# Computing the gate and up products of five FFN units during attention, and keeping them raw in SBUF

## The chip, the core and the metric

The kernel runs on one core of a Trainium2 chip. The metric is the device time in microseconds of one execution. A core has TensorE (PE in the profile: matrix products; PEld are its weight loads), VectorE (DVE), ScalarE (ACT), GpSimd (POOL) and SyncE (SP, which issues DMAs here). Each engine works through its own instructions in order; they wait for one another by semaphores.

## The reference

A two-block "sandwich" on x of 2048 tokens by 256 features:

```python
x = x + layernorm(attention(layernorm(x), Wq, bq, Wk, bk, Wv, bv, Wo))   # causal, 16 heads of 16, 4 key heads, bf16
x = x + layernorm(ffn0(layernorm(x), W1, W2, W3))    # silu(x W1^T) * (x W3^T), Walsh-Hadamard over 1024, W2^T; f32
x = x + layernorm(decay_mix(layernorm(x)))           # 256 x 256 matrix of decays, plus bias
x = x + layernorm(moe(layernorm(x)))                 # 8 experts, all computed, weights from a router
```

The change concerns the attention and the gate (x W1^T) and up (x W3^T) products of ffn0.

## The kernel before

The tokens are cut into four blocks (`NB`) of 512 (`B`, four tiles of 128).

**Attention** (`attention_plan`, run by the functions with `stage1` in their names) is a list of items in one order; every engine takes from it the items that it has a part in. There are 16 stages s: query block s // 4 with key group s % 4. A stage has 5, 13, 21 or 30 "turns", one for each exponential tile. An item ("max", s, i) computes scores of a stage into one of three PSUM score buffers (`pair`, two banks each) on TensorE (L1039), and VectorE reduces them to row maxima (L833). An item ("exp", s, i) computes scores again with the maximum folded in (L1058), and ScalarE takes the exponential (L920). ("pv", ...) are the products with the values (L1079), which gather in one bank (`o_ps`). Maxima run a stage ahead of the exponentials; both kinds share the three score buffers in turn, so TensorE must wait for the reader of three items ago.

Everything else that TensorE makes in this part, transpositions of queries, keys, outputs, output projections ("aT", "y"), Hadamard products ("w2T", L1117), goes through the one bank `misc`, in a fixed order: `misc_turn` waits until all items before it are copied out (semaphore `misc_drained`). `BESIDE` says at which turn of a stage these items and the layernorm items stand. A layernorm is ("ln_stats", (what, b)) on VectorE, a root on GpSimd (L701), ("ln_apply", ...) and, for "post", ("x1", b), the residual sum: "post" normalises the attention's output of block b (on GpSimd, L617 and L621, sum L636), "ffn" the input of ffn0. ("x1T", 0) transposes block 0's normalised input, VectorE copies it to `X[0]` (L814). ("prep13", j) splits a quarter of W1 and W3 into a high and a low part on GpSimd.

**The FFNs** (`ffn_plan`, functions with `stage2`): ffn0 has eight units of 128 hidden features a block, so units 0 to 7 are block 0. ("gu", n) on TensorE is eight products of 512 columns (L1619, L1620): gate and up, two feature halves, high and low weights. Then, each on another engine: silu on ScalarE (L1322), product with up on VectorE (L1418), high part on ScalarE (a copy, L1294), low part on GpSimd (L1248); ("down", n) on TensorE takes both (L1586 to L1590), two units behind gu. The order on every engine is gu(n), down(n-2), gu(n+1), and so on; `HALVES` says behind which half unit the chains of other work stand. The last attention block's projection, layernorm and residual (`LAST_BLOCK`) are among these: halves 0, 2, 4, 5, 9, 10, 13, and the gate on the residuals at half 17. The input of block 1 is made at halves 5, 5 and 10, the first split of expert weights stands at half 8. Gate and up use `pair[n % 2]`, down accumulates in `pair[2]`.

The second FFN follows in the same manner, with three products in place of two (L1625 to L1627).

## Time and profile before

| | |
|---|---|
| median of three runs | 837.5 us (835.71 to 839.66) |
| the profiled execution | 838.52 us |
| its span, first to last instruction | 836.7 us |
| granted TensorE clock, mean | 0.976 of full speed |
| PE busy | 748.5 us (89%) |
| DVE busy | 602.2 us (72%) |
| ACT busy | 510.3 us (61%) |
| POOL busy | 420.9 us (50%) |

A share is the time in which an engine had an instruction under way. Products overlap in TensorE, so its busy time is not the sum of what they occupy; how often they start says that. The granted clock is 1.0 at 2.4 GHz and 0.5 at 1.2 GHz.

### The profile page before, as it was taken

To read this page: it belongs to the slowest core of one execution; us is meant where nothing else is said; L and a number is where in the kernel's file an instruction comes from. 1 tells how busy PE (TensorE), PEld (TensorE's weight loads), DVE (VectorE), ACT (ScalarE), POOL (GpSimd) and SP (SyncE) were. 2 spreads that over 40 slices of the span, in tenths; PEclk is the share of its full clock that TensorE was granted. 3 is DMA by queue.
4 is the path that set the end of the run, shared out by engine and by line. 5 is a ranking of instruction groups with operands and counts; after the bars stand their busy time and mean duration, and the time that the engine had idled before them with its cause. 6 is when DMAs were issued, how large, how long until landed. Compare 5 with 4: busy or idle time off the path is not lost.

```text
span 836.7 us, 14270 instructions
## 1 busy us (share of the span) xinstructions
PE 748.5 (89%) x5375; PEld 481.2 (58%) x5375; DVE 602.2 (72%) x1059; ACT 510.3 (61%) x684; POOL 420.9 (50%) x496
## 2 busy tenths in 40 slices
PE   5776887888888999898899999899999999999995
PEld 2443343333333333233368887687888788878885
DVE  6889999999898999999466577857846644561223
ACT  2654998788888988788944556445443434343332
POOL 4352363434133222340875675667667466756663
PEclk9879999999999999899999999999999999999998
DMA  4001003000020000010000001311110020003000
GB/s 112 2 2 26 2 1 102 2 1 27 2 76 1 2 1 1 2 51 2 1 13 14 25 26 51 135 44 50 43 60 26 0 102 1 26 1 101 1 26 26
DMA packets 20164, 24.83 MB, mean 30 GB/s; under 512 B 3168, under 2 KB 18528, under 8 KB 19072
## 3 DMA queue, kind: packets, MB, share of 16 engines
q1 hardware_dynamic: 20096, 23.91, 9.2%
q8 instruction: 44, 0.72, 0.3%
q14 instruction: 24, 0.20, 0.1%
HBM read 20.17 MB, written 2.16 MB: 27 GB/s over the span
## 4 chain that ended last, share of the span: by engine, by line
PE 60%; DVE 25%; ACT 8%; issue 4%; POOL 3%; DMA 0%; DVEq 0%; ACTq 0%; POOLq 0%
DVE pmax L833 18%; PE pair L1625 7%; PE pair L1626 7%; PE pair L1627 7%; ACT pexp L920 5%; PE pair L1039 4%; PE pair L1590 4%; PE pair L1586 4%; PE pair L1587 4%; PE pair L1058 4%; PE pair L1619 3%; PE pair L1620 3%; PE tail L1079 2%; PE tail L1658 1%; PE tail L1017 1%
## 5 line engine op out<-in xcount | busy, mean ns | idle before, releaser
L833 DVE TENSOR_REDUCE pmax<-pair 128x2 f32<-128x1024 f32 (+3 forms) x296 | 307.6, 1090 | 25.1 <-PE pair L1039 12.9
L920 ACT ACTIVATE pexp<-pair 128x1024 bf16<-128x1024 f32 (+1 forms) x276 | 273.8, 1012 | 48.8 <-PE pair L1058 21.9
L1418 DVE TENSOR_TENSOR act<-act,pair 128x512 f32<-128x512 f32 x96 | 65.9, 687 | 145.4 <-ACT act L1322 144.8
L1248 POOL TENSOR_TENSOR hid<-act,hid 128x512 fp32r<-128x512 f32 x96 | 125.4, 1308 | 83.8 <-ACT hid L1294 83.7
L1294 ACT ACTIVATE hid<-act 128x512 fp32r<-128x512 f32 x96 | 60.5, 630 | 130.9 <-POOL act L1277 107.5
L1058 PE MATMUL pair<-qmt,kz 64*128 64x512 bf16 (+3 forms) x640 | 114.8, 359 | 25.7 <-DVE pmax L833 20.1
L1039 PE MATMUL pair<-kz,qt 64*128 64x512 bf16 (+3 forms) x640 | 115.8, 365 | 21.4 <-ACT pexp L920 10.5
L662 POOL CAST qtok<-negm 128x16 bf16<-128x16 f32 (+1 forms) x20 | 4.8, 240 | 217.3 <-DVE negm L846 203.9
L1277 POOL TENSOR_TENSOR act<-act,wb 128x512 f32<-128x512 f32 x62 | 81.9, 1322 | 42.9 <-DVE act L1418 42.7
L1322 ACT ACTIVATE act<-pair 128x512 f32<-128x512 f32 x96 | 57.0, 594 | 59.4 <-PE pair L1627 34.8
L1058 PEld LDWEIGHTS pair<-qmt,kz 64*128 64x128 bf16 x640 | 34.4, 93 | 89.0 <-issue 79.0
L1079 PE MATMUL tail<-pexp,v 128*32 128x512 bf16 (+3 forms) x640 | 80.2, 364 | 5.3 <-ACT pexp L920 3.5
L1039 PEld LDWEIGHTS pair<-kz,qt 64*128 64x128 bf16 x640 | 32.5, 96 | 67.4 <-ACT pexp L920 48.1
L1619 PE MATMUL pair<-X,w 128*128 128x512 f32 x128 | 51.4, 402 | 0.1
L1079 PEld LDWEIGHTS tail<-pexp,v 128*32 128x32 bf16 x640 | 20.6, 93 | 52.7 <-issue 37.8
L1625 PE MATMUL pair<-X,wgate 128*128 128x512 f32 x128 | 50.9, 397 | 0.0
L1620 PE MATMUL pair<-X,w 128*128 128x512 f32 x128 | 50.4, 394 | 0.0
L1626 PE MATMUL pair<-X,wgate 128*128 128x512 f32 x128 | 50.0, 391 | 0.0
L1627 PE MATMUL pair<-X,wgate 128*128 128x512 f32 x128 | 49.9, 390 | 0.0
L1625 PE MATMUL pair<-X,wup 128*128 128x512 f32 x128 | 49.8, 389 | 0.0
L1627 PE MATMUL pair<-X,wup 128*128 128x512 f32 x128 | 49.8, 389 | 0.0
L1626 PE MATMUL pair<-X,wup 128*128 128x512 f32 x128 | 49.8, 389 | 0.0
(226 smaller groups left out, 1464.6 us busy)
## 6 DMA issues: line engine op xcount, KB each, us to landing
wb<-router_rows SPq DMA_DIRECT2D x8, 1024.0 KB, 4.7
stage<-in_wg SPq DMA_DIRECT2D x8, 256.0 KB, 2.8
stage<-in_wu SPq DMA_DIRECT2D x8, 256.0 KB, 3.1
...
```

The source lines that it names most:

```text
L833: ins = nc.vector.tensor_reduce(pmax[s % 2][:, R * t + pr:R * t + pr + 3:2, c], ps[:, :, at:at + w], AX.X, ALU.max)
L920: nc.scalar.activation(pexp[n % PEXP][:, :, 0:w], pair[score_no[it] % 3][:, :, 0:w], ACT.Exp, scale=DH ** -0.5).then_inc(S["exp_done"], 1)
L1039: m = mm(ps[:, j, at:at + w], qt[s % 2][rows, P * t:P * (t + 1)], kz[rows, g, pr, B * c:B * c + w], start=True, stop=not diag)
L1058: m = mm(ps[:, j, at:at + B - c0], kz[rows, g, pr, P * kt:P * (kt + 1)], qmt[n % 2][rows, c0:B], start=True, stop=not diag)
L1079: m = mm(o_ps[HP * r:HP * (r + 1), c0:B], v[:, kt, HP * g:HP * (g + 1)], pexp[n % PEXP][:, i, at:at + B - c0], start=(kt == 0), stop=(kt = ...
L1248: g.tensor_tensor(hid[n % 3][1][:], act_s[n % 3][:], hid[n % 3][0][:].bitcast(F32), ALU.subtract).then_inc(S["lo_done"], 1)
L1277: g.tensor_tensor(act_s[n % 3][:], act_s[n % 3][:], wb[e // 4][:, e % 4, :], ALU.mult).then_inc(S["scaled"], 1)
L1619: mm(ps, whi, x, start=(c == 0), stop=False)
L1620: m = mm(ps, wlo, x, start=False, stop=(c == KC - 1))
L1625: mm(ps, whi, xhi, start=(c == 0), stop=False)
L1626: mm(ps, whi, xlo, start=False, stop=False)
L1627: m = mm(ps, wlo, xhi, start=False, stop=(c == KC - 1))
```

## The change

Units 1, 3, 5, 6 and 7 of block 0 get their gate and up products in stages 10 to 14 of the attention. Each unit has two pieces (gate, up); a piece is four products into `misc`, two at one turn (`early_c0`) and two at the next (`early`). ScalarE copies the piece as float32 into SBUF that is unused then (`early_gu`: rows of `x23`, for unit 7 `yT`). In the FFN, TensorE skips these units' "gu"; silu and VectorE's product read the pieces from SBUF. For this, block 0's chain moves ahead: statistics, normalisation and residual of its attention output from stage 14 to stage 7, the statistics and normalisation of its FFN input from stage 15 to 9, the latter's arithmetic from VectorE to GpSimd, its transposition from stage 15 to 10, the copy from VectorE to ScalarE, into a tile of its own (`X_first`).

```diff
     12: [(1, ("hadamard", 1)), (14, ("decay", 0))],
     13: [(1, ("decay", 1)), (5, ("w2T", 1, 0)), (7, ("w2lo", 1, 0)), (9, ("w2T", 1, 1)), (11, ("w2lo", 1, 1)),
          (14, ("decay", 2))],
-    14: [(1, ("ln_stats", ("post", 0))), (3, ("ln_apply", ("post", 0))), (3, ("x1", 0)), (16, ("decay", 3))],
-    15: [(12, ("ln_stats", ("ffn", 0))), (14, ("ln_apply", ("ffn", 0))), (13, ("ln_stats", ("post", 1))),
+    14: [(16, ("decay", 3))],
+    15: [(13, ("ln_stats", ("post", 1))),
          (15, ("ln_apply", ("post", 1))), (15, ("x1", 1)), (16, ("ln_stats", ("post", 2))),
-         (18, ("ln_apply", ("post", 2))), (18, ("x1", 2)), (18, ("x1T", 0))],
+         (18, ("ln_apply", ("post", 2))), (18, ("x1", 2))],
+}
+
+
+EARLY_UNITS = (1, 3, 5, 6, 7)
+EARLY_AT = {
+    1: ((10, 10), (10, 14)),
+    3: ((11, 4), (11, 7)),
+    5: ((12, 10), (12, 16)),
+    6: ((13, 14), (13, 18)),
+    7: ((14, 10), (14, 20)),
+}
+NORMED_EARLY = {
+    7: [(2, ("ln_stats", ("post", 0))), (4, ("ln_apply", ("post", 0))), (8, ("x1", 0))],
+    9: [(3, ("ln_stats", ("ffn", 0))), (5, ("ln_apply", ("ffn", 0)))],
+    10: [(4, ("x1T", 0))],
 }
 
 
...
             at(base, ("xT", nb))
             for t in range(TB):
                 at(turns[t], ("qkv", nb, t))
-        for i, it in BESIDE.get(s, ()):
+        for i, it in BESIDE.get(s, []) + NORMED_EARLY.get(s, []):
             at(i, it)
+        for n_, places in EARLY_AT.items():
+            for m, (stage, turn) in enumerate(places):
+                if stage == s:
+                    at(turn, ("early_c0", n_, m))
+                    at(turn + 1, ("early", n_, m))
         for i in range(n):
             plan += side.get(i, [])
             u, iu = units.index((s, i // size)), i % size
...
                         ins = nc.gpsimd.tensor_scalar(ybf[:, t, :], ybf[:, t, :], rsb[:, k % 3, t:t + 1], None,
                                                       ALU.mult)
                     link(ins)
+                elif it == ("ln_apply", ("ffn", 0)):
+                    k = lnb[("ln_stats", it[1])]
+                    pool.wait_ge(S["misc_full"], misc_no[("xT", NB - 1)] + 1)
+                    pool.wait_ge(S["rs_ready"], rs_no[it] + 1)
+                    for t in range(TB):
+                        ins = nc.gpsimd.tensor_scalar(xn[:, t, :], x1[:, t, :], mvb[:, k % 3, t, 0:1], None,
+                                                      ALU.subtract)
+                    link(ins)
+                    for t in range(TB):
+                        ins = nc.gpsimd.tensor_scalar(xn[:, t, :], xn[:, t, :], rsb[:, k % 3, t:t + 1], None, ALU.mult)
+                    ins.then_inc(S["xn_ready"], 1)
                 elif it[0] == "ln_tile":
                     b, t = it[1:]
                     k = lnb[("ln_stats", ("in", b))]
...
                     dve.wait_ge(S["pv_done"], pv_of[exp_no[last_exp[s]]] + 1)
                     dve.wait_ge(S["misc_full"], misc_no[("oT", s - 2)] + 1)
                     nc.vector.tensor_copy(osb[s % 2][:], o_ps).then_inc(S["o_evac"], 1)
-                elif it in COPIES_BY_DVE:
-                    dve.wait_ge(S["misc_full"], misc_no[it] + 1)
-                    nc.vector.tensor_copy(X[0][:], misc_bf).then_inc(S["misc_drained"], 1)
                 elif it == ("kT", 0, 0):
                     dve.wait_ge(S["misc_full"], misc_no[it] + 1)
                     for pr in range(2):
...
                         act.wait_ge(S["misc_full"], misc_no[("oT", s - 2)] + 1)
                     cp(osb[s % 2][:], o_ps).then_inc(S["o_evac"], 1)
                 elif kind == "x1T":
-                    cp(X[0][:], misc_bf).then_inc(S["misc_drained"], 1)
+                    cp(X_first, misc_bf).then_inc(S["misc_drained"], 1)
+                elif kind == "early":
+                    cp(early_gu(it[1])[it[2]], misc).then_inc(S["misc_drained"], 1)
                 elif kind == "aT":
                     if it[1]:
                         act.wait_ge(S["misc_full"], misc_no[("y", it[1] - 1, 1)] + 1)
...
                             m = nc.tensor.transpose(misc_bf[:, c, P * t:P * (t + 1)], xn[:, t, P * c:P * (c + 1)],
                                                     ident_b[:])
                     m.then_inc(S["misc_full"], 1)
+                elif kind in ("early_c0", "early"):
+                    n, m_ = it[1:]
+                    c = int(kind == "early")
+                    pe.wait_ge(S["misc_drained"], misc_no[("x1T", 0)] + 1)
+                    pe.wait_ge(S["prep13_done"], KC * (m_ + 1))
+                    whi, wlo = (w[:, c, P * n:P * (n + 1)] for w in w13[m_])
+                    mm(misc, whi, X_first[:, c, :], start=(c == 0), stop=False)
+                    m = mm(misc, wlo, X_first[:, c, :], start=False, stop=(c == KC - 1))
+                    if c:
+                        m.then_inc(S["misc_full"], 1)
                 elif kind == "w2T":
                     h, q = it[1:]
                     pe.wait_ge(S["butter_done"], h + 1)
...
         hid = [[sb(r3, f"hid{j}_{i}", [P, B], F32R) for i in range(2)] for j in range(3)]
         X = [X0] + [sb(r3, f"X{i}", [P, KC, B], F32R) for i in range(1, 6)]
         wgu = [[sb(r3, f"w{m}_{i}", [P, E, KC, F1], F32R) for i in range(2)] for m in ("gate", "up")]
+        with ExitStack() as r4:
+            X_first = sb(r4, "X_first", [P, KC, B], F32R)[:]
         tok = sb(r3, "tok", [P, TB, D], F32)
         yT = sb(r3, "yT", [P, KC, B], F32)
         acc_tok = acc[:, :, :].rearrange("p h (t d) -> p (h t) d", d=D)
         LAST_Z = ("z", NB - 1)
         x23 = sb(r3, "x23", [P, NT, D], F32)
+
+        in_rows = lambda n: X_first if n == 0 else X[n % 2][:]
+
+        def early_gu(n):
+
+            i = EARLY_UNITS.index(n)
+            if i < NB:
+                both = x23[:, TB * i:TB * i + TB, :].rearrange("p t d -> p (t d)")
+                return [both[:, 0:B], both[:, B:2 * B]]
+            return [yT[:, 0, :], yT[:, 1, :]]
+
+        gus = lambda n: n - sum(u < n for u in EARLY_UNITS)
         wT = sb(r3, "wT", [E, B], F32)
 
         router = dtmp[:].rearrange("p t d -> p (t d)").bitcast(F32)
...
                     n = it[1]
                     if n:
                         high(n - 1)
-                    act.wait_ge(S["gu_full"], n + 1)
+                    if n in EARLY_UNITS:
+                        act.wait_ge(S["misc_drained"], misc_no[("early", n, 0)] + 1)
+                    else:
+                        act.wait_ge(S["gu_full"], gus(n) + 1)
                     if n >= 3:
                         act.wait_ge(S["lo_done"], n - 2)
-                    nc.scalar.activation(act_s[n % 3][:], pair[n % 2][:, 0, :], ACT.Silu).then_inc(S["silu_done"], 1)
+                    gate = early_gu(n)[0] if n in EARLY_UNITS else pair[n % 2][:, 0, :]
+                    nc.scalar.activation(act_s[n % 3][:], gate, ACT.Silu).then_inc(S["silu_done"], 1)
                 elif it == ("down", NU - 2):
                     high(NU - 1)
                 elif kind == "x1T":
                     b = it[1]
                     if b >= 2:
-                        act.wait_ge(S["gu_full"], C0 * (b - 1))
+                        act.wait_ge(S["gu_full"], gus(C0 * (b - 1)))
                     cp(X[b % 2][:], back_bf).then_inc(S["back_drained"], 1)
                 elif kind == "x2T":
                     cp(X[2][:], tail[:]).then_inc(S["x_hi"], 1)
                 elif kind == "x3T":
                     b = it[1]
                     if b:
-                        act.wait_ge(S["gu_full"], NU0 + UB * (b - 1))
+                        act.wait_ge(S["gu_full"], gus(NU0 + UB * (b - 1)))
                     cp(x3_parts(b)[0][:], tail[:]).then_inc(S["x_hi"], 1)
                 elif kind == "lf" and it[1][0] in BY_SCALAR:
                     what, b = it[1]
...
                     pe.wait_ge(S["misc_drained"], n_misc)
                 elif kind in ("x1T", "yT", "x2T", "mix", "x3T", "route", "routeT", "wT", "yT2") and back_no[it]:
                     pe.wait_ge(S["back_drained"], back_no[it])
-                if kind == "gu":
+                if kind == "gu" and it[1] not in EARLY_UNITS:
                     n = it[1]
                     first_ffn, b, u, last = unit(n)
                     if n == 0:
```

Waits on `gu_full` elsewhere count with `gus` in the same way.

## Rows read from the trace of the kernel before

**Rows 1.** Chain that ended last, by line, from the page.

```profile
DVE pmax L833 18%; PE pair L1625 7%; PE pair L1626 7%; PE pair L1627 7%; ACT pexp L920 5%; PE pair L1039 4%; PE pair L1590 4%; PE pair L1586 4%; PE pair L1587 4%; PE pair L1058 4%; PE pair L1619 3%; PE pair L1620 3%; PE tail L1079 2%; PE tail L1658 1%; PE tail L1017 1%
```

**Rows 2.** Stretch, length; busy (x) of PE, PEld, DVE, ACT, POOL; granted clock; DMA.

```profile
136.30:162.50 26.20, 20.59 (x206) 8.50 (x206) 25.13 (x27) 17.58 (x23) 7.20 (x8) 0.93 0.17 58
162.50:189.90 27.40, 22.29 (x236) 9.59 (x234) 25.19 (x27) 24.03 (x27) 14.31 (x28) 1.00 0.01 2
189.90:215.20 25.30, 21.55 (x220) 8.81 (x220) 25.02 (x27) 22.42 (x24) 11.10 (x10) 1.00 0.07 22
215.20:243.10 27.90, 23.47 (x236) 9.69 (x236) 25.22 (x27) 24.25 (x26) 3.80 (x5) 0.94 0.16 39
243.10:267.80 24.70, 19.93 (x192) 7.85 (x192) 19.69 (x22) 22.45 (x27) 9.36 (x10) 1.00 0.08 23
267.80:305.20 37.40, 34.58 (x292) 13.10 (x292) 35.23 (x37) 32.91 (x38) 12.05 (x37) 1.00 0.01 1
305.20:343.00 37.80, 34.97 (x278) 12.52 (x276) 36.14 (x39) 32.13 (x36) 8.05 (x18) 1.00 0.01 2
343.00:382.40 39.40, 34.91 (x270) 12.02 (x268) 37.33 (x48) 30.98 (x34) 16.53 (x22) 0.91 0.09 28
...
415.00:450.40 35.40, 33.58 (x158) 26.57 (x157) 22.49 (x61) 17.09 (x27) 25.38 (x24) 0.95 0.05 16
450.40:519.90 69.50, 69.50 (x351) 57.16 (x350) 45.55 (x119) 41.05 (x69) 44.61 (x45) 1.00 0.11 31
```

**Rows 3.** Costliest groups, from the page (busy, mean ns of one | idle before).

```profile
L920 ACT ACTIVATE pexp<-pair 128x1024 bf16<-128x1024 f32 (+1 forms) x276 | 273.8, 1012 | 48.8 <-PE pair L1058 21.9
L1418 DVE TENSOR_TENSOR act<-act,pair 128x512 f32<-128x512 f32 x96 | 65.9, 687 | 145.4 <-ACT act L1322 144.8
L1248 POOL TENSOR_TENSOR hid<-act,hid 128x512 fp32r<-128x512 f32 x96 | 125.4, 1308 | 83.8 <-ACT hid L1294 83.7
L1294 ACT ACTIVATE hid<-act 128x512 fp32r<-128x512 f32 x96 | 60.5, 630 | 130.9 <-POOL act L1277 107.5
...
L1322 ACT ACTIVATE act<-pair 128x512 f32<-128x512 f32 x96 | 57.0, 594 | 59.4 <-PE pair L1627 34.8
```

**Rows 4.** Timeline of stage 12 (start, length, engine, line).

```profile
285.71 7.05 DVE L833 TENSOR_REDUCE pmax<-pair 128x2 f32<-128x1024 f32 x6 [0.19 <-PE pair L1039]
...
289.51 0.39 PE L1058 MATMUL pair<-qmt,kz 64*128 64x512 bf16 x2
...
289.89 0.39 PE L1039 MATMUL pair<-kz,qt 64*128 64x512 bf16 x2
...
290.21 0.39 PE L1079 MATMUL tail<-pexp,v 128*32 128x512 bf16 x2
...
290.64 0.39 PE L1058 MATMUL pair<-qmt,kz 64*128 64x512 bf16 x2
```

**Rows 5.** Timeline of the FFN's head.

```profile
423.68 2.49 POOL L1248 TENSOR_TENSOR hid<-act,hid 128x512 fp32r<-128x512 f32 x2
...
424.99 0.97 PE L1590 MATMUL pair<-hid,w 128*128 128x512 f32 x2 [1.82 <-POOL hid L1248]
...
430.82 0.39 PE L1619 MATMUL pair<-X,w 128*128 128x512 f32 x1
...
432.63 0.39 PE L1586 MATMUL pair<-hid,w 128*128 128x512 f32 x1
```

**Rows 6.** Timeline of VectorE in stage 14: one block's statistics, first and last of four rows.

```profile
344.67 1.39 DVE L742 BATCH_NORM_STATS2 bn<-ybf 128x6 f32<-128x256 bf16 x4
...
346.71 0.17 DVE L748 TENSOR_SCALAR veb<-mvb 128x4 bf16<-128x4 bf16 x1
```

**Rows 7.** Tile ybf, GpSimd's instructions from 340 us (duration ns min/median/max).

```profile
L617 POOL TENSOR_SCALAR ybf<-ybf,mvb x12: 922/922/935, 349.9 to 416.4; 128x256 bf16<-128x256 bf16 x12
...
L636 POOL TENSOR_TENSOR x<-x,ybf x3: 2117/2119/2151, 357.4 to 421.1; 128x1024 bf16<-128x1024 bf16 x3
```

**Rows 8.** VectorE's subtraction of two SBUF tiles, line L1503, same columns.

```profile
L1503 DVE TENSOR_TENSOR wd<-stage,wd x8: 678/1096/1777, 532.9 to 600.6; 128x512 fp32r<-128x512 f32 x8
```

27 lines of the change are left out of this document (16 added, 11 removed).

## The prediction

> **What bounds the kernel now.** I read the chain of work that ended last first. It names two engines for the attention and one for what follows: VectorE's row maxima (L833) have 18% of the span, most of the rest is TensorE: scores and value products, then the FFN's [rows 1]. The busy time by stretch then shows where each rules [rows 2]. I cut the span at the first exponential of each attention stage: stage 7 begins at 136.3 us, 9 at 189.9, 10 at 215.2, 11 at 243.1, 12 at 267.8, 13 at 305.2, 14 at 343.0, 15 at 382.4; the attention ends at 415. In stages 7 to 10 and 12 to 14 VectorE is busy for all but 0.3 to 2.7 us; in stage 11 ScalarE is (22.45 of 24.70). From 415.0 on TensorE is: 33.58 of 35.40 in block 0's FFN, then 69.50 of 69.50. So a product removed behind 415 gives back its whole time, if what feeds TensorE keeps up. One put into the attention costs what it delays VectorE or ScalarE.
>
> How tight the attention is can be seen in one cycle of stage 12 [rows 4]. The maxima run back to back (7.05 us for six, 1.18 each). Exponential's scores start at 289.51, maximum's scores at 289.89, the value products at 290.21, the next scores at 290.64. A stream of 512 columns occupies TensorE about 0.23 us (worked out below), so some 0.15 us are free before the maximum's scores and 0.2 us before the next ones. "Busy" counts 0.39 us a product; it overstates TensorE's load, and the price of a product must come from start to start.
>
> **What is removed.** Unit 4 of the FFN starts its eight gate and up products at 430.82 and its successor on TensorE starts at 432.63 [rows 5]: 1.81 us for 8, 0.226 each. (The mean duration of 0.39 would give 15.6 us for the 40 products; that is latency, not occupancy.) Five units are 5 x 1.81 = 9.05 us. Behind 415 they also covered something, so I walked the new order from the same rows.
>
> **The head of the FFN, step by step.** ScalarE's silu takes 0.59, VectorE's product 0.69, ScalarE's copy (high part) 0.63, GpSimd's subtraction (low part) 1.31 [rows 3]; with about 0.1 us at each hand-over a unit's silu to its high part is 2.2 us, and ScalarE runs these chains one after the other, with its other work between. Down products need 6 x 0.226 = 1.36 us. Block 0's down products of unit 7 end at 450.4 now. In the new order: gate and up 0 at 415.0 to 416.9; the last block's transposition waits until 419.3, since unit 1 no longer fills that time (1.9 us lost); unit 2 to 421.5; down 0 and 1 with the two output projections to 425.0; unit 4 to 426.8; down 2 to 428.2. Here VectorE's layernorm of block 1, queued between its products for units 2 and 3, holds product 3 until about 429. Down 3 ends near 431.5. Then GpSimd's split of the first expert's weights (2 x 1.3) and its root for block 3 stand ahead of low part 4: down 4 waits about 3.5 us and ends near 437.1. Down 5, unit 8, down 6, unit 9, down 7 follow at TensorE's pace, to 444.8. The gate on block 3's residual is met (VectorE adds it near 438.6, TensorE asks at 441.6). That is 5.6 us earlier. It contains a gain: the statistics of block 0 (2.2 us [rows 6]) stand no longer ahead of those of block 1 on VectorE, so GpSimd ends its two late normalisations that much earlier, and low part 0, at 423.68 now, with 1.82 us of TensorE waiting [rows 5], begins near 421.5.
>
> One doubt: VectorE's product for the early units reads gate and up from SBUF. No such form stands in the trace with these operands; the nearest is VectorE's subtraction of two SBUF tiles of this size, which took 678 to 1777 ns, median 1096 [rows 8], against 687 with a PSUM operand [rows 3]. One or two of the five lie on the path: 0.4 each, at most 1.1. I take 0.6, so the head gains 5.0; bounds 3 (two waits of 1.1, and a clock drop as at 425) and 9.05 + 1.82 = 10.9 (every wait hidden). The Trainium skill (SBUF — State Buffer, Who interferes with whom) says that a VectorE instruction with two SBUF inputs contends with a GpSimd instruction that reads SBUF. By this rule the longer of those durations are waits for GpSimd, and the low part beside each product makes them likely here; it is rival 3.
>
> From 450 to 520 TensorE has no gap [rows 2], so the gain is carried.
>
> **What the attention gets.** Ten pieces, each four products of 512 columns (0.9 us of TensorE, in two halves before neighbouring exponentials) and a ScalarE copy from PSUM of 0.59, as silu's [rows 3]; and block 0's transposition with a ScalarE copy of 1,024 columns, about an exponential's 1.02 [rows 3]. They all pass through the one spare PSUM bank, as key and output transpositions do. The price comes from stages that differ by such items: stage 9 has none beyond the regular ones, and VectorE is idle 25.30 - 25.02 = 0.28 us. Stages 8 and 12 have three (one transposition, two projections): 2.21 and 2.17. Stage 13 has two (the Hadamard products): 1.66. That is 0.64, 0.63 and 0.69 us an item [rows 2], though their TensorE and ScalarE times differ. I take 0.65 for each of 11: 7.2 us. Bounds: 0.25 (a half of 0.45 fills a free slot of 0.2, ScalarE's copy falls into its slack [rows 4]) and 0.9 (all of TensorE's time delays the ring of three score buffers): 2.8 and 9.9.
>
> **Moved work.** Statistics on VectorE take 344.67 to 346.88 = 2.2 us with their small casts [rows 6]. Block 0's residual statistics go from stage 14 to 7, both bound by VectorE: nothing. Block 0's FFN statistics go from stage 15 behind the last maximum, where VectorE is not needed, into stage 9: +2.2. Its normalisation leaves VectorE for GpSimd: 8 x 0.92 = 7.4 us [rows 7], in stage 9, behind one weight split and ahead of the next (11.10 busy of 25.30 now [rows 2], about 19.5 then with its root). In stage 7 (7.20 busy of 26.20) GpSimd gets 7.4 for block 0's attention output and 2.1 for the residual [rows 7]. Behind either stands its turn for the negated maxima; should it be late there, the exponentials of the next stage wait. The room left says it isn't. No DMA moves; SyncE's loads wait for splits that stay in time. ScalarE takes block 0's copy over.
> Stage 14 took 39.40 us with VectorE idle 2.07, with no extra item: 1.8 over stage 9. The granted clock was 0.91 in it, and TensorE had been kept waiting by those statistics. I count this drop as gone: -1.8. A new one in stage 7 (0.93 already) or 9 would cost the same; none in the sum.
>
> **Sum.** 7.2 + 2.2 - 1.8 = +7.6 in the attention, -5.0 behind it: +2.6. The profiled execution took 838.5 us (span 836.7 and 1.8 around it), 1.0 above the median of 837.5; the sum gives 841.1 for it, 840.1 for the median. I say 840.
>
> **Rivals.** (1) *Hidden pieces, faster.* Free slots of TensorE take the halves: 2.8 + 2.2 - 1.8 = +3.2, and the head of the FFN gains 9: -5.8, 832. For it: TensorE's real occupancy in the cycle is some 0.7 of 1.18 us. Against it: the score buffers' round trip is as long as two maxima, and the stages with extra items show their price. It needs less than 0.3 us of VectorE idle a piece. (2) *Price in full, slower.* A piece costs its 0.9 us of TensorE, 9.9 + 2.2, the stage 14 drop moves to stage 7 or 9 (0), and the starved head gets a clock drop (gain 3.3): +8.8, 846. For it: between 417 and 437 TensorE waits about 7.5 us in my walk, and the granted clock of 0.95 between 415.0 and 450.4 [rows 2] went with far less. It decides from 0.8 us a piece. (3) *Shared operands at the head.* Every early product takes 1.1 to 1.8 us, GpSimd's low parts slip as well: four on the path at 0.4 to 1.1 leave a gain of about 3: +4.6, 842. (4) *Stage 7 or 9 late:* GpSimd misses its turn, or a clock drop: +1.8 each; it only shifts the others, and is in the range.
>
> **Numbers.** Chances: forecast 0.43 (own range 837 to 843), rival 1 0.22, rival 2 0.25, rival 3 0.10. A change within 0.5% (833.3 to 841.7) can't be told from none here. Faster 0.22; same 0.45 (most of the forecast, a little of 1 and 3); slower 0.33. Range 831 to 847, which leaves out the ends of rivals 1 and 2.
>
> **What would show it.** Right: stage 9 lasts 27.5 us; stages 10, 12 and 13 are longer by 1 to 2 us each, 14 shorter by about 2.5; the attention ends near 422.5; the down products of unit 7 end near 452.5 (30 us behind it, not 35.4); GpSimd or ScalarE ahead of TensorE in the waits of that stretch. Wrong: maxima that stay back to back in stages 12 and 13 (rival 1), a half clock in stage 7, 9 or behind the attention (rival 2), products over 1 us at L1418's successor (rival 3). A step I would have missed is a queue: a copy of a raw piece that holds up ScalarE's exponentials, or the spare bank being late for the maxima's transposition.

## The result, and the profile after

The changed kernel takes 850.05 us, median of 4 runs (848.50 to 851.25), against 837.25 for the kernel before on the same chip, median of 4 (835.71 to 839.66): ratio 1.0149, interval 1.0133 to 1.0165. It is 1.5% slower. The forecast was 840, with a range of 831 to 847; rival 2 gave 846. The profiled execution took 851.25 us, with a span of 849.4.

The granted clock and the busy time by stretch, cut as in [rows 2]: stages 7 to 15, then the head of the FFN (from gate and up 0 to the end of block 0's down products), then the rest. Columns: start and end, length; busy time (and instructions) of PE, PEld, DVE, ACT, POOL; granted clock; DMA share and GB/s.

```profile
138.00:168.10 30.10, 21.35 (x206) 8.51 (x206) 28.81 (x38) 17.60 (x22) 17.60 (x18) 0.89 0.19 58
168.10:195.50 27.40, 22.29 (x236) 9.63 (x234) 25.19 (x27) 24.04 (x27) 14.31 (x28) 1.00 0.00 1
195.50:224.20 28.70, 23.30 (x220) 8.88 (x220) 27.49 (x38) 22.52 (x24) 19.42 (x19) 0.88 0.06 19
224.20:253.90 29.70, 25.00 (x252) 11.03 (x252) 25.70 (x27) 25.90 (x29) 3.79 (x5) 1.00 0.15 36
253.90:280.70 26.80, 22.45 (x201) 8.90 (x200) 19.78 (x22) 23.50 (x29) 9.37 (x10) 1.00 0.07 21
280.70:320.10 39.40, 36.27 (x300) 13.98 (x300) 35.69 (x37) 33.81 (x41) 12.10 (x37) 1.00 0.01 1
320.10:360.90 40.80, 36.60 (x286) 13.25 (x284) 36.62 (x39) 32.99 (x39) 8.01 (x18) 1.00 0.00 1
360.90:398.90 38.00, 34.64 (x278) 12.62 (x276) 35.39 (x37) 31.62 (x36) 6.12 (x12) 1.00 0.09 28
398.90:430.90 32.00, 25.84 (x208) 9.03 (x206) 19.00 (x41) 28.60 (x31) 15.25 (x17) 1.00 0.00 1
430.90:463.00 32.10, 25.69 (x118) 18.96 (x117) 23.02 (x61) 16.70 (x27) 23.33 (x22) 0.95 0.05 17
463.00:532.50 69.50, 69.50 (x351) 57.13 (x350) 46.63 (x118) 41.04 (x69) 45.30 (x46) 1.00 0.10 31
```

Against [rows 2] stages 10 to 13 are 1.8 to 3.0 us longer each, though VectorE is busy only 0.1 to 0.5 us more in them and ScalarE 0.9 to 1.7 (stage 12: 35.69 against 35.23 and 33.81 against 32.91, in 39.40 against 37.40). Stages 7 and 9 are longer by 3.9 and 3.4, and both have a granted clock below 0.9; stage 14 has lost its drop (1.00 against 0.91). In the head, TensorE is busy 25.69 of 32.10 against 33.58 of 35.40. The last row carries 69.50 us as before.

To a hundredth, from the starts of the first exponentials: stages 7 to 15 last 30.11, 27.45, 28.69, 29.71, 26.72, 39.39, 40.81, 38.01 and 31.79, where they were 26.17, 27.45, 25.30, 27.90, 24.63, 37.43, 37.84, 39.35 and 32.35. Stage 7 starts 1.7 us later (137.98; nothing ahead of it was changed, and executions of these kernels differ there, from 135.6 to 138.0). So the attention ends at 430.7 instead of 414.7, that is 15.9 later, and the head takes 32.4 instead of 35.6, to the copy of block 0's sum: -3.2. Together +12.7, the whole difference of the spans.

The chain that ended last, by line (maxima L861, exponentials L948, attention scores L1071 and L1090, value products L1111, FFN gate and up L1682 and L1683, down L1649 to L1653, the second FFN's products L1688 to L1690):

```profile
DVE pmax L861 13%; ACT pexp L948 7%; PE pair L1688 7%; PE pair L1689 7%; PE pair L1690 7%; PE pair L1071 5%; PE pair L1090 4%; PE pair L1653 4%; PE pair L1649 4%; PE pair L1650 4%; PE tail L1111 3%; PE pair L1682 2%; PE pair L1683 2%; PE tail L1721 1%; DVE act L1481 1%
```

The maxima have 13% of the chain where they had 18% [rows 1]. The reader is to see that what gates the attention has moved away from VectorE: its maxima run back to back less often, with 35.8 us of idle time ahead of them in all where the kernel before had 25.1.

A half of a piece in stage 14, on TensorE (start, length):

```profile
385.47 0.50 PE L1151 MATMUL tail<-X_first,w 128*128 128x512 f32 x1
385.81 0.40 PE L1152 MATMUL tail<-X_first,w 128*128 128x512 f32 x1
386.13 0.39 PE L1090 MATMUL pair<-qmt,kz 64*128 64x512 bf16 x2
```

From the first start to the start of the next attention product it is 0.66 us, for two products. The same pair takes 0.45 in the FFN, at the rate of [rows 5]. All 20 halves show 0.66 or 0.67. The attention's own stream has a step of 0.31 to 0.32 too, between scores and value products, both bf16 (289.89 to 290.21 in [rows 4]); so 0.23 is the pace of products of one kind, and in these rows a change of kind costs about 0.1, also where the type stays.

Stage 7, VectorE, GpSimd and TensorE:

```profile
141.88 1.39 DVE L773 BATCH_NORM_STATS2 bn<-ybf 128x6 f32<-128x256 bf16 x4
143.08 2.34 POOL L709 TENSOR_TENSOR w<-stage,w 128x1024 fp32r<-128x1024 f32 x1
143.72 1.72 DVE L778 CAST mvb<-mv 128x8 bf16<-128x8 f32 x1
146.83 0.61 PE L1071 MATMUL pair<-kz,qt 64*128 64x512 bf16 x2 [4.11 <-DVE pmax L861]
```

A cast of 128x8, 0.17 us where GpSimd subtracts nothing, took 1.72: it ended at 145.44, and GpSimd's subtraction of weights at 145.42. (The head has another, 1.18 us long, that ended 0.02 after GpSimd's subtraction of L1346, and the kernel before has two, of 1.29 and 1.19.) VectorE's queue stood, TensorE waited 4.11 us for a score buffer, and then ran at half clock (1.2 GHz) for 6.8 us, from 146.4; the kernel before has 3.4 us of it in this stage. The Trainium skill (SBUF — State Buffer, Who interferes with whom) says that a cast of VectorE can take the ports it shares with GpSimd, and that whoever issues first holds them for the whole instruction; the two ends agree.

The waits of the head of the FFN (engine, line, releaser: sum, times, longest):

```profile
ACT hid L1350 <- DVE act L1481: 12.8, 7, 3.4
DVE act L1481 <- ACT act L1382: 11.4, 6, 6.1
PEld pair L1653 <- POOL hid L1304: 5.9, 4, 4.3
PE pair L1653 <- POOL hid L1304: 4.0, 2, 3.8
```

The chain from silu (L1382) over product (L1481), high part (L1350) and low part (L1304) to down (L1653) is what TensorE waits for now. ScalarE makes the high part of a unit before the silu of the next, so silu, product and high part run one unit after the other: ScalarE waited 12.8 us for VectorE's products, and they 11.4 for silu. No run changed this order. Rows of the chain, and what stands between (L789 normalises block 1's FFN input):

```profile
435.62 2.02 DVE L1481 TENSOR_TENSOR act<-act,x 128x512 f32<-128x512 f32 x1 [0.59 <-ACT act L1382]
443.02 1.68 DVE L789 TENSOR_SCALAR xn<-dtmp,rsb 128x256 bf16<-128x256 bf16 x4
444.63 0.68 DVE L1481 TENSOR_TENSOR act<-act,x 128x512 f32<-128x512 f32 x1
451.76 2.50 POOL L1304 TENSOR_TENSOR hid<-act,hid 128x512 fp32r<-128x512 f32 x2
453.07 0.77 PE L1653 MATMUL pair<-hid,w 128*128 128x512 f32 x2 [3.81 <-POOL hid L1304]
```

GpSimd's low part of unit 3 and then its split (447.56 to 450.09) and its root for block 3 (450.39 to 451.78) come ahead of low part 4, whose high part was ready at 448.0, and down 4 waits 3.81 us; TensorE then runs at half clock for 3.4 us, from 453.6, as the kernel before does from 425.3.

### The profile page after: what moved, and what is told of

It reads as the page before. It is cut to its first block, busy times and chain, and to the rows that moved or that the text cites. A ratio compares the mean times of both kernels' runs of the same rounds, so it can differ in the third digit from the quotient of the medians.

```text
span 849.4 us, 14305 instructions
## 1 busy us (share of the span) xinstructions
PE 752.5 (89%) x5375; PEld 478.4 (56%) x5375; DVE 604.6 (71%) x1050; ACT 515.6 (61%) x695; POOL 429.1 (51%) x504
## 4 chain that ended last, share of the span: by engine, by line
PE 61%; DVE 21%; ACT 10%; issue 5%; POOL 1%; DMA 0%; ACTq 0%; DVEq 0%; POOLq 0%
DVE pmax L861 13%; ACT pexp L948 7%; PE pair L1688 7%; PE pair L1689 7%; PE pair L1690 7%; PE pair L1071 5%; PE pair L1090 4%; PE pair L1653 4%; PE pair L1649 4%; PE pair L1650 4%; PE tail L1111 3%; PE pair L1682 2%; PE pair L1683 2%; PE tail L1721 1%; DVE act L1481 1%
## 5 line engine op out<-in xcount | busy, mean ns | idle before, releaser
L861 DVE TENSOR_REDUCE pmax<-pair 128x2 f32<-128x1024 f32 (+3 forms) x296 | 309.8, 1089 | 35.8 <-PE pair L1071 21.1
L948 ACT ACTIVATE pexp<-pair 128x1024 bf16<-128x1024 f32 (+1 forms) x276 | 273.1, 1012 | 56.6 <-PE pair L1090 30.6
L1304 POOL TENSOR_TENSOR hid<-act,hid 128x512 fp32r<-128x512 f32 x96 | 125.4, 1308 | 81.0 <-ACT hid L1350 80.9
L1481 DVE TENSOR_TENSOR act<-act,pair 128x512 f32<-128x512 f32 x91 | 62.4, 686 | 141.9 <-ACT act L1382 141.3
L1350 ACT ACTIVATE hid<-act 128x512 fp32r<-128x512 f32 x96 | 60.5, 630 | 139.2 <-POOL act L1333 107.9
L1071 PE MATMUL pair<-kz,qt 64*128 64x512 bf16 (+3 forms) x640 | 115.1, 363 | 28.4 <-ACT pexp L948 14.0
L1090 PE MATMUL pair<-qmt,kz 64*128 64x512 bf16 (+3 forms) x640 | 115.6, 362 | 21.4 <-DVE pmax L861 16.4
L1111 PE MATMUL tail<-pexp,v 128*32 128x512 bf16 (+3 forms) x640 | 79.9, 365 | 5.2 <-ACT pexp L948 3.4
L1382 ACT ACTIVATE act<-pair 128x512 f32<-128x512 f32 x91 | 54.0, 593 | 50.0 <-PE pair L1690 34.2
L1090 PEld LDWEIGHTS pair<-qmt,kz 64*128 64x128 bf16 x640 | 33.8, 94 | 87.8 <-issue 78.4
L1071 PEld LDWEIGHTS pair<-kz,qt 64*128 64x128 bf16 x640 | 32.2, 95 | 70.5 <-ACT pexp L948 48.9
L1111 PEld LDWEIGHTS tail<-pexp,v 128*32 128x32 bf16 x640 | 20.6, 93 | 54.1 <-issue 39.0
L1688 PE MATMUL pair<-X,wgate 128*128 128x512 f32 x128 | 50.9, 397 | 0.0
L1690 PE MATMUL pair<-X,wgate 128*128 128x512 f32 x128 | 49.9, 390 | 0.0
L1688 PE MATMUL pair<-X,wup 128*128 128x512 f32 x128 | 49.8, 389 | 0.0
L1690 PE MATMUL pair<-X,wup 128*128 128x512 f32 x128 | 49.8, 389 | 0.0
L1682 PE MATMUL pair<-X,w 128*128 128x512 f32 x96 | 38.1, 397 | 0.1
L1649 PE MATMUL pair<-hid,wd 128*128 128x512 f32 x96 | 37.9, 395 | 0.0
```

Source lines behind the costliest of these rows:

```text
L861: ins = nc.vector.tensor_reduce(pmax[s % 2][:, R * t + pr:R * t + pr + 3:2, c], ps[:, :, at:at + w], AX.X, ALU.max)
L948: nc.scalar.activation(pexp[n % PEXP][:, :, 0:w], pair[score_no[it] % 3][:, :, 0:w], ACT.Exp, scale=DH ** -0.5).then_inc(S["exp_done"], 1)
L1071: m = mm(ps[:, j, at:at + w], qt[s % 2][rows, P * t:P * (t + 1)], kz[rows, g, pr, B * c:B * c + w], start=True, stop=not diag)
L1090: m = mm(ps[:, j, at:at + B - c0], kz[rows, g, pr, P * kt:P * (kt + 1)], qmt[n % 2][rows, c0:B], start=True, stop=not diag)
L1111: m = mm(o_ps[HP * r:HP * (r + 1), c0:B], v[:, kt, HP * g:HP * (g + 1)], pexp[n % PEXP][:, i, at:at + B - c0], start=(kt == 0), stop=(kt = ...
L1304: g.tensor_tensor(hid[n % 3][1][:], act_s[n % 3][:], hid[n % 3][0][:].bitcast(F32), ALU.subtract).then_inc(S["lo_done"], 1)
```

## The experiments

All times are medians with the ratio to the kernel before on the same chip and its interval. "Pieces" are the ten early products. The stage lengths are taken as above, from each run's profile. The diffs are shortened to the lines that carry the edit; bookkeeping of semaphore counts is left out.

**The moved chain alone.** No piece is made; the FFN computes all its units.

```diff
-EARLY_UNITS = (1, 3, 5, 6, 7)
+EARLY_UNITS = ()
-EARLY_AT = {1: ((10, 10), (10, 14)), ...}
+EARLY_AT = {}
```

> The moved chain alone: block 0's layernorms and transposition as in the changed kernel, but no piece is made early and the FFN computes all units. Theory A (the pieces cost about 1.1 us each on the attention's score ring, the chain the rest): stages 7 and 9 are 3.9 and 3.4 us longer as in the changed kernel, stage 10 about 0.6, stage 14 about 4 shorter, the FFN's head about 1.5 earlier: 2 to 3 us over before, 840. Theory B (the pieces are nearly free, the moved chain and its clock drops are the loss): 846 or more.

838.41 us, 1.0016 (1.0006 to 1.0025). Stage by stage against before: stage 7 +3.3, stage 9 +3.3, stage 10 (with the transposition) +0.6, stage 14 -3.5, stage 15 -0.6, the head -3.7.

```profile
136.70:166.20 29.50, 21.33 (x206) 8.64 (x206) 28.01 (x38) 17.66 (x23) 17.63 (x18) 0.88 0.18 59
193.60:222.20 28.60, 23.15 (x221) 8.89 (x222) 27.52 (x38) 22.33 (x25) 19.39 (x19) 0.88 0.05 19
275.30:312.70 37.40, 34.55 (x292) 13.10 (x292) 35.24 (x37) 32.93 (x38) 12.06 (x37) 1.00 0.00 1
350.50:386.40 35.90, 32.88 (x270) 11.77 (x268) 34.98 (x37) 30.86 (x33) 6.11 (x12) 1.00 0.10 30
418.50:450.40 31.90, 31.90 (x159) 25.75 (x158) 21.28 (x62) 16.95 (x28) 23.24 (x22) 1.00 0.06 18
```

These are stages 7, 9, 12 and 14 and the head. In the head TensorE is busy in all 31.90 us with all products in it: neither the 1.82 us for low part 0 [rows 5] nor the half clock behind it is there any more. So the chain's move alone gives all that the head gains, and more than the changed kernel has (32.4).

Two of the stage differences hold a drop of the clock of the kernel before: its stage 10 has 3.4 us of half clock and its stage 14 has 6.8, and this run has neither. The last but one experiment below has the same items in these stages as the kernel before, at full clock, and they last 27.53 and 38.09 us there. Against these the transposition costs 0.95 in stage 10, and stage 14 gives 2.2 for the statistics gone from it; the other 1.26 are the clock.

Stages 7 and 9 also differ among the eleven profiled executions that have the chain moved as here. Stage 7 lasts from 28.95 to 30.11 us and its cast takes from 0.56 to 1.72, always until GpSimd's subtraction ends; without the cast it is 28.4 to 28.5 in all of them. So the wait of the cast passes into the stage in full. Stage 9 lasts 28.10 to 28.20 in the six that have 3.4 us of half clock in it and 28.59 to 28.69 in the five that have 6.8: 0.5 us for 3.4 us of half clock.

**The pieces made and not used.** As the changed kernel, but the FFN computes all its units itself.

```diff
-EARLY_UNITS = (1, 3, 5, 6, 7)
+MADE_UNITS = (1, 3, 5, 6, 7)      # pieces are made for these
+EARLY_UNITS = ()                  # and the FFN takes none of them
```

> The attention of the changed kernel with all ten pieces, but the FFN computes all eight units of block 0 again and never reads the pieces. Theory A: the attention ends about 14 us late as in the changed kernel, the head of the FFN gains only what GpSimd's earlier end gives (1.5): 850 to 852, so that leaving five units out is worth 1 to 2 us. Theory B: the five units are worth their 9 us of TensorE: 857 to 859.

848.26 us, 1.0132 (1.0115 to 1.0149). Against the chain alone stages 10 to 14 are longer by 1.23, 2.10, 1.96, 2.99 and 2.13: 10.4 us for ten pieces, 1.04 each. The two places in stage 10 cost 1.23 and the two in stage 13 2.99, so the price depends on the place; what sets it was not tried. All other stages agree within 0.04. Its stage 12 and its head:

```profile
278.70:318.10 39.40, 36.27 (x300) 13.97 (x300) 35.70 (x37) 33.81 (x41) 12.10 (x37) 1.00 0.01 1
428.90:460.90 32.00, 32.00 (x160) 25.79 (x159) 21.32 (x62) 16.98 (x28) 23.32 (x22) 1.00 0.05 18
```

32.0 us with 40 products more than the changed kernel, which takes 32.4. Leaving five units out, 9.05 us of TensorE, gives nothing; by the ratios the kernel that uses the pieces is no faster than the one that throws them away (1.0149 against 1.0132, with intervals that overlap).

**What in a piece costs.** Two runs of the kernel with unused pieces, one with ScalarE copying 64 of 512 columns, one with TensorE's products 64 columns wide.

```diff
-cp(early_gu(it[1])[it[2]], misc).then_inc(...)
+cp(early_gu(it[1])[it[2]][:, 0:64], misc[:, 0:64]).then_inc(...)
```

> As the run with unused pieces, but ScalarE copies 64 of each piece's 512 columns (about 0.2 us in place of 0.6). If ScalarE's copy is what delays the maxima, each piece loses some 0.4 us of its price and the time is 4 us under the run with unused pieces. If TensorE's products are, at most 1 us under.

846.82 us, 1.0116 (1.0101 to 1.0131). Stages 10 to 14 are 1.7 us shorter in all: 0.17 a piece.

```diff
-mm(misc, whi, X_first[:, c, :], ...)
-m = mm(misc, wlo, X_first[:, c, :], ...)
+mm(misc[:, 0:64], whi, X_first[:, c, 0:64], ...)
+m = mm(misc[:, 0:64], wlo, X_first[:, c, 0:64], ...)
```

> As the run with unused pieces, but each of the forty products takes 64 columns in place of 512, while ScalarE copies all 512 columns. If TensorE's products are what delays the maxima, the forty products lose about 0.17 us each and the time is 5 to 7 us under the run with unused pieces. If ScalarE's copy is, at most 2 us under.

844.42 us, 1.0082 (1.0067 to 1.0097). Stages 10 to 14 are 5.1 us shorter: 0.51 a piece. Two narrow products still hold TensorE 0.34 us from start to next start, against 0.66 for wide ones, so 20 halves let it go 6.5 us earlier, and 5.1 of them came back. The width of the products is half of the price and the copy a sixth. At least half of the price is thus TensorE's time, though TensorE has idle time in these stages. What is left, about 0.36 a piece (1.04 - 0.51 - 0.17), goes with neither width; the 0.34 us that a narrow half still holds TensorE can make it up, which no run here shows.

**Four products at one turn.** From the run with unused pieces.

```diff
                     at(turn, ("early_c0", n_, m))
-                    at(turn + 1, ("early", n_, m))
+                    at(turn, ("early", n_, m))
```

> The run with unused pieces, but a piece's four products stand together at one turn. Two halves of two products hold TensorE 0.66 us each in the trace, 1.33 a piece, though the same products take 0.226 each in the FFN. If what is added is a cost of each break in TensorE's stream of one kind (0.2 us a break), four in a row take 1.12 us and the attention gets about 2 us shorter: 846.3. If each product is slow by itself between the attention's (0.33), the piece stays at 1.33 and the time is the same or, with one longer delay in place of two, up to 2 us over.

850.19 us, 1.0157 (1.0133 to 1.0182).

```profile
292.41 0.50 PE L1152 MATMUL tail<-X_first,w 128*128 128x512 f32 x1
292.75 0.39 PE L1153 MATMUL tail<-X_first,w 128*128 128x512 f32 x1
292.98 0.39 PE L1152 MATMUL tail<-X_first,w 128*128 128x512 f32 x1
293.21 0.40 PE L1153 MATMUL tail<-X_first,w 128*128 128x512 f32 x1
293.54 0.39 PE L1091 MATMUL pair<-qmt,kz 64*128 64x512 bf16 x2
```

The reader is to look at the starts: 0.34, 0.23, 0.23, 0.33. The products among themselves go at the FFN's 0.23, and about 0.1 is lost at either edge, where the stream changes between the FFN's products and the attention's. A piece in one go holds TensorE 1.13 us and not 2 x 0.66. So the break is what costs, as the expectation put it first, but its time (846.3) missed: the attention is 1.1 us longer, not 2 shorter (stages 10 to 14 now 30.42, 26.92, 39.46, 40.78, 38.12). That one longer delay costs what the edges save is a guess; it stays open.

**The statistics tile by tile.** The chain alone, with the statistics of block 0 spread over turns 1 to 4 of stage 7 and 2 to 5 of stage 9, so that the statistics of three of the four tiles are single instructions between maxima, and seven instructions stay in a row where there were ten.

```diff
-    7: [(2, ("ln_stats", ("post", 0))), (4, ("ln_apply", ("post", 0))), (8, ("x1", 0))],
-    9: [(3, ("ln_stats", ("ffn", 0))), (5, ("ln_apply", ("ffn", 0)))],
+    7: [(1, ("bn", ("post", 0), 0)), (2, ("bn", ("post", 0), 1)), (3, ("bn", ("post", 0), 2)),
+        (4, ("ln_stats", ("post", 0))), (6, ("ln_apply", ("post", 0))), (9, ("x1", 0))],
+    9: [(2, ("bn", ("ffn", 0), 0)), (3, ("bn", ("ffn", 0), 1)), (4, ("bn", ("ffn", 0), 2)),
+        (5, ("ln_stats", ("ffn", 0))), (7, ("ln_apply", ("ffn", 0)))],
```

> The moved chain alone, with block 0's two sets of statistics cut up: one tile's statistics (0.4 us) at each of three turns ahead of the rest. If the 3.3 us that stages 7 and 9 each take over before are the 2.2 us of statistics plus what TensorE loses at a low clock after it has been kept waiting for them, each of these stages gets 0.7 to 1 us shorter, the half clock is gone from at least one of them, and the time is 1.5 to 2 us under the chain alone (838.4). If the low clock costs nothing there: the same time.

837.62 us, 0.9998 (0.9989 to 1.0008). Stage 7 is 1.15 shorter than in the chain alone and stage 9 0.5; the latter is no gain of the edit, as six executions without it have 28.10 to 28.20 there too, with the same 3.4 us of half clock. A half clock stands in both still (6.8 us at 144.8 and 3.4 at 202.8, and one more of 3.4 in stage 10, at 233.5). The cast met no subtraction of GpSimd here and took 0.17 us, where the chain alone had 0.95:

```profile
146.55 0.17 DVE L774 CAST mvb<-mv 128x8 bf16<-128x8 f32 x1
147.00 1.04 POOL L728 TENSOR_TENSOR sdb<-veb,half 128x4 bf16<-128x4 bf16 x1 [3.55 <-DVE veb L775]
```

So of the 1.15 us the cast is 0.8, and the shorter row has the other 0.3 to 0.4; the drop of the clock came without either.

**The second factor from PSUM.** The changed kernel, with VectorE's product reading a PSUM bank where it would read the raw up piece. One extra product of TensorE ahead of unit 0 fills that bank, so the product with up is left out: the second factor of the five units is another unit's partial sum.

```diff
-up = early_gu(n)[1] if n in EARLY_UNITS else pair[n % 2][:, 1, :]
+up = pair[1 if n in EARLY_UNITS else n % 2][:, 1, :]
```

> The changed kernel, but VectorE's product of the five early units takes its second factor from a PSUM bank that one extra product of TensorE fills (what it multiplies with is another unit's partial sum; the raw up pieces are still made and not read). If two SBUF operands make VectorE wait for GpSimd, the product of unit 1 (2.02 us) and of unit 7 (1.36) fall to 0.69, and the head gets 0.5 to 1.5 us shorter. If they were slow for another reason they stay.

848.71 us, 1.0132 (1.0114 to 1.0149). All of VectorE's products take 0.68 or 0.69 us. In the changed kernel those of unit 1 and unit 7 took 2.02 and 1.36 and ended 0.55 us after GpSimd's instruction beside them (437.64 and 437.09, 458.03 and 457.48), the others 0.68 or 0.69. The trace agrees with the rule of the Trainium skill (the same section) that a VectorE instruction with two SBUF inputs contends with GpSimd's reads. But the head takes 32.66, not less: another 3.4 us of half clock (6.8 in all, from 448.1), and low part 4 ahead of TensorE as before. Up to unit 8 the products come up to 0.5 us earlier than in the changed kernel (28.7 against 29.2 us behind the head's start), and the longer half clock takes that back; the ratios, 1.0132 and 1.0149, overlap. So shared operands are at most a small part of the loss, and the expected 0.5 to 1.5 us did not come.

**GpSimd's split later.** The changed kernel, with the first split of expert weights at half 26 in place of 8.

```diff
-    ("split_gu", 0): (8,),
+    ("split_gu", 0): (26,),
```

> The changed kernel, with the first split of expert weights (1.2 us of ScalarE, 2.6 of GpSimd) at half 26 in place of half 8. If TensorE's 3.8 us wait for unit 4's low part comes from GpSimd's queue, the head from gate and up 0 to unit 7's end gets about 2.5 us shorter (32.4 to 30): 847.5. If the wait comes from VectorE's and ScalarE's serial chain of silu, product and high part, at most 1 us.

848.30 us, 1.0131 (1.0108 to 1.0155). The head is 31.46, 1.0 shorter, with no half clock in it any more; from there to the end it is 386.5 us instead of 386.1. TensorE still waits 2.99 us for low part 4:

```profile
443.01 1.29 POOL L1304 TENSOR_TENSOR hid<-act,hid 128x512 fp32r<-128x512 f32 x1 [2.01 <-ACT hid L1350]
444.17 0.63 ACT L1350 ACTIVATE hid<-act 128x512 fp32r<-128x512 f32 x1 [0.76 <-DVE act L1481]
446.36 1.39 POOL L732 TENSOR_TENSOR sdb<-veb,half 128x4 bf16<-128x4 bf16 x1 [2.06 <-DVE veb L779]
447.72 2.51 POOL L1304 TENSOR_TENSOR hid<-act,hid 128x512 fp32r<-128x512 f32 x2
```

High part 4 is ready at 444.80, but GpSimd's next instruction is the root for block 3, which waits 2.06 us for VectorE's statistics; low part 4 starts behind it, at 447.72. So the number fits the second case of the expectation and the trace the first: it is GpSimd's queue, with the root in place of the split. No run moved the root.

**Block 1's input out of the head.** Statistics and normalisation of block 1's FFN input at turns 19 and 20 of stage 15, with VectorE in GpSimd's place for blocks 1 and 2; the pieces used (first), made and not used (second), used and the split at half 26 (third).

```diff
-    ("input", 1): (5, 5, 10),
+    ("input", 1): (10,),
...
-         (18, ("ln_apply", ("post", 2))), (18, ("x1", 2))],
+         (18, ("ln_apply", ("post", 2))), (18, ("x1", 2)),
+         (19, ("ln_stats", ("ffn", 1))), (20, ("ln_apply", ("ffn", 1)))],
```

> The changed kernel (all ten pieces, used), with the two edits of the run before: blocks 1 and 2 and block 1's FFN input normalised by VectorE in stage 15's tail. If VectorE's layernorms in the head are what swallowed the five units, the head falls from 32.4 to about 27: 844.5. If the chain of each unit (2.2 us of silu, product, high part, and GpSimd's low part) is the bound by itself, to 30 or more: 847.5.

846.86 us, 1.0107 (1.0091 to 1.0124); head 30.10.

> As the run before, but the FFN computes all eight units again and doesn't read the pieces. The head then is that of the run without pieces (29 to 30.5 us). The difference to the run before is what five units are worth once the layernorms are out of the way: 2 to 4 us if VectorE was the bound, 0 if the chain of each unit is.

848.10 us, 1.0129 (1.0112 to 1.0146); head 31.94.

> The changed kernel with the norms of blocks 1 and 2 and block 1's FFN input on VectorE in stage 15's tail, and the first split of expert weights at half 26. If the 3.4 us for which TensorE still waits for unit 4's low part is GpSimd's queue (the split and block 3's root), the head falls from 30.1 to 27.5 or less and the five units are worth 4 us or more. If the wait only moves to the next unit's low part, since silu, product and high part run one unit after the other behind block 3's layernorm, it stays above 29.

845.98 us, 1.0105 (1.0083 to 1.0127); head 29.10. TensorE still waits for GpSimd, for low part 4 behind block 3's root:

```profile
448.63 0.72 PE L1654 MATMUL pair<-hid,w 128*128 128x512 f32 x2 [2.43 <-POOL hid L1305]
```

Without the normalisation between VectorE's products, the five units left out give 1.84 us; with the split later as well 2.8 (31.94 - 29.10), of 9.05, and 0.4 of it is paid back behind the head (386.4 to the end, against 386.1). Each thing taken out of the chain's way gave something, and the next one stood behind it. Block 3's layernorm is still there: its root ahead of low part 4, and its normalisation (2.71 us on VectorE) ahead of the product of unit 6.

**Two units in the tail of the attention.** Units 3 and 5 get their pieces at turns 18 to 25 of stage 15, where VectorE has no maxima left and copies them; VectorE also normalises blocks 1 and 2 in GpSimd's place, and block 0's chain stays in stages 14 and 15.

```diff
+EARLY_UNITS = (3, 5)
+EARLY_AT = {3: ((15, 18), (15, 20)), 5: ((15, 22), (15, 24))}
...
-    ("split_gu", 0): (8,),
+    ("split_gu", 0): (26,),
```

> Another place for the early pieces: only units 3 and 5, in the second half of stage 15, where the maxima are over and VectorE is idle; VectorE copies the pieces, normalises blocks 1 and 2, and block 0's input chain stays in stages 14 and 15. If a piece costs what it delays the maxima, it costs little here (under 0.3 us each): the attention ends within 1.2 us of the run with the norms on VectorE alone (413.0), the head gets 0 to 3.6 shorter: 831 to 834. If TensorE's own 0.9 us a piece is the price wherever it stands, 836 or more.

838.20 us, 1.0010 (0.9998 to 1.0021). Stage 15 takes 36.75 instead of 32.35, and the head 30.96. A turn with a half takes 1.3 to 1.8 us, without 0.92:

```profile
401.67 0.50 PE L1151 MATMUL tail<-X_first,w 128*128 128x512 f32 x1
402.00 0.40 PE L1152 MATMUL tail<-X_first,w 128*128 128x512 f32 x1
402.33 0.39 PE L1090 MATMUL pair<-qmt,kz 64*128 64x512 bf16 x2
```

It holds TensorE the same 0.66 us, and the tail had nothing free either: the four pieces cost 4.4, 1.1 each (block 0's transposition stands in stage 15 of the kernel before too). Against the next run, which has the same norms on VectorE and no piece, it is 0.6% slower by the ratios.

**The kernel before, VectorE normalising blocks 1 and 2.** No early piece, nothing moved; normalisation and sum of the attention output of blocks 1 and 2 go from GpSimd to VectorE.

```diff
-                if it[0] == "ln_apply" and it[1][0] == "post":      # GpSimd
+                if it == ("ln_apply", ("post", 0)):
...
-                elif it[0] == "x1":                                 # GpSimd
+                elif it == ("x1", 0):
...
-                elif kind == "x1" and it[1] == NB - 1:              # VectorE
+                elif kind == "x1" and it[1]:
```

> The kernel before with one edit and no early piece: VectorE, which is idle behind the last maximum, normalises and adds blocks 1 and 2 of the attention's output in place of GpSimd (1.8 and 0.7 us in place of 7.3 and 2.1). If the moved chain's gain in the head (3.7 us) was GpSimd coming free earlier for low part 0, the head gets as short here without stages 7 and 9 getting longer: 3.5 to 4 us under before, 833.5. If it was the block 0 work gone from stages 14 and 15, no gain.

833.50 us, 0.9948 (0.9927 to 0.9969): 0.5% faster than the kernel before, and 2.0% faster than the changed one by the two ratios. Its stages 10, 14 and 15 and its head, then the sum on VectorE and GpSimd's first low part:

```profile
215.20:242.70 27.50, 22.02 (x236) 9.55 (x236) 25.18 (x27) 24.02 (x27) 3.85 (x5) 1.00 0.16 39
342.60:380.70 38.10, 33.06 (x270) 11.74 (x268) 36.98 (x48) 30.98 (x34) 16.47 (x22) 1.00 0.09 29
380.70:413.30 32.60, 26.37 (x217) 9.50 (x215) 28.34 (x79) 28.70 (x31) 3.87 (x7) 1.00 0.00 1
413.30:445.20 31.90, 31.90 (x159) 25.82 (x158) 21.25 (x62) 16.94 (x27) 17.00 (x14) 1.00 0.06 18
```

```profile
407.94 0.69 DVE L799 TENSOR_TENSOR x<-x,ybf 128x1024 bf16<-128x1024 bf16 x1
417.51 1.29 POOL L1250 TENSOR_TENSOR hid<-act,hid 128x512 fp32r<-128x512 f32 x1 [10.28 <-ACT hid L1296]
```

GpSimd now waits 10.28 us ahead of low part 0, where it was late [rows 5]; the sum takes 0.69 us where GpSimd's took 2.1 [rows 7]. The head has TensorE busy in all of it, and takes 3.7 us less. Stages 10 and 14 have no half clock in this execution and are 0.37 and 1.26 us shorter; the edit touches neither, and the next run, with the same norms, has 3.4 us of half clock in stage 14 again. The head alone is most of the 0.5%: 3.7 us, where the medians on the same chip differ by 4.1.

With this run beside it the moved chain has a price. Both have a head of 31.9 us, and the chain alone is 0.7% slower by the two ratios (1.0016 and 0.9948): what it gained in the head was GpSimd's free time, to be had without moving anything.

**The same with block 1's input in the tail.**

```diff
-    ("input", 1): (5, 5, 10),
+    ("input", 1): (10,),
...
+         (19, ("ln_stats", ("ffn", 1))), (20, ("ln_apply", ("ffn", 1)))],
```

> The run with blocks 1 and 2 normalised by VectorE, and block 1's FFN input also normalised in stage 15's tail, not between the products for units 2 and 3. No early piece. If the head (31.9 us) is bound by TensorE, it stays. If it is bound by the chain of silu, product, high and low part with VectorE's layernorms between, product 3, now 13.2 us behind the head's start, comes at about 9.5, and the head gets 1.5 to 3 us shorter: 831.5.

833.86 us, 0.9959 (0.9944 to 0.9974), the same. Product 3 comes 1.6 us sooner behind the head's start (11.6 against 13.2), but TensorE waits for nothing there in either:

```profile
413.80:445.70 31.90, 31.90 (x159) 25.82 (x158) 17.72 (x49) 17.09 (x27) 16.17 (x14) 1.00 0.05 18
```

## Why the prediction was wrong

It named the mechanism of rival 2 and gave it 0.25: a piece costs more than TensorE's idle slots give, the clock drop moves to stages 7 and 9, the head is starved. That came, and was dearer still: 12.8 us over the median of before, against 8.8. Three terms failed.

**The price of a piece.** Taken at 0.65 for 11 items, 7.2 in all. The runs show 10.4 for the ten pieces and, by the two profiles, 0.6 for the transposition: 11.0, past the upper bound of 9.9. The price came from stages that differ by transpositions, projections and Hadamard products [rows 2], read as VectorE's idle time. The transposition itself was dearer than that, 0.95 at equal clock, and a piece is another thing. In the plan a half was 0.45 of TensorE, by the FFN's rate [rows 5], and the bound of 0.9 a piece with it. But that rate holds within a row of f32 products; set between bf16 attention products a pair holds TensorE 0.66 us, 1.33 a piece, and 20 halves 13.3 us where the FFN had 9.05. The bound from above was itself a step short. The rows for it were at hand: [rows 4] have 0.32 us from the second scores to the value products where the pace in a row is 0.23.

**Stages 7 and 9.** The statistics moved to stage 7 were costed at nothing, since stage 14 is bound by VectorE too; they cost 3.3 us there (chain alone). Stage 9 was costed at 2.2 and took 3.3. Stage 14 gave back 3.5 and stage 15 0.6. The sum booked stage 14 at -1.8, for the clock alone, and stage 7 at 0. Stage 14 gave 2.2 for the statistics and 1.3 for the clock; stage 7 paid for the statistics, for a cast that waited for GpSimd (0.4 to 1.6 us over its 0.17) and for 3.4 us more of half clock. That the two ends nearly cancel, 3.3 for 3.5, is chance, as the clock and the cast differ from one execution to the next. In stage 9 the drop of the clock came on top of the 2.2. The chain's move is thus +3.1 in the attention by these five lengths; the terms had +2.2 - 1.8 and 0.65 for the transposition, +1.05.

**The head.** Forecast -5.0, came -3.2. The step that failed is the walk behind down 4. That GpSimd is free earlier was put into a walk of the shortened order, and the chain alone shows that it makes the head 3.7 shorter with every product still in it. Then TensorE has no gap and the head is 31.9 us of products. The five units left out should take 9.05 from that and took nothing: 32.4. The units' chain over ScalarE, VectorE and GpSimd, with the last block's layernorm and the next block's input queued in it, is as long with gate and up made early. Rival 2's gain of 3.3 for the head is met in number alone: it came from GpSimd, and not from the units. VectorE's products stand at 2.8, 4.7, 7.9, 13.7, 15.6, 19.3, 23.8, 25.7 and 29.2 us behind the head's start, and with the pieces unused at 2.8, 5.1, 7.4, 13.2, 15.1, 18.9, 23.3, 25.1 and 28.0. The walk followed this chain up to down 4, where it found a wait of about 3.5 (3.81 in the trace), and then let units 5 to 9 follow "at TensorE's pace", down 7 at 444.8. They followed at the chain's. Even a head free of block 1's normalisation and of the split gives 2.8 of the 9.05. How much of the rest is block 3's layernorm and how much the order of silu and high part no run separates.

**What held.** What follows the head carries its time (386.1 us to the end in both); the split and the root ahead of low part 4 make down 4 wait; stage 14 lost its drop; and half clocks stand in stage 7, in stage 9 and behind the attention. As a sign of rival 2 only stage 9 tells, and stage 7 by its length (6.8 us, not 3.4): the kernel before had a half clock in stage 7 and behind the attention already.

**The sum of the errors**, by the profiled executions, where the forecast was +2.6 and +12.7 came: pieces and transposition 3.8 (11.0 against 7.2); stages 7, 9, 14 and 15 2.1 (3.3 + 3.3 - 3.5 - 0.6 = 2.5 against 2.2 - 1.8 = 0.4); the head 1.8; 0.7 more in stages 7 to 14 than in the two runs from which these terms are taken; and 1.7 ahead of stage 7, in unchanged code. That is 10.1.

**Rivals.** Rival 1, hidden pieces, is out: 1.04 a piece. Rival 3, shared operands, has its rows (2.02 and 1.36 us) and at most 0.5 us in the head. Rival 4 is in the price of stages 7 and 9, as the clock drop and, in stage 7, as the cast that waits for GpSimd.

**Open.** What the last 0.36 us of a piece is; why one delay of 1.13 us costs as much as two of 0.66; what the head would take with block 3's root behind low part 4; and what brings the clock down in stage 7 once the statistics are spread. The move of the chain costs 0.16% by the ratios (1.0006 to 1.0025), while the profiled executions give nothing (span 836.4 against 836.7), the one of the kernel before having drops of the clock in stages 10 and 14.
